# In-projection of two small attentions with rows normalised two steps ahead and stores waited for later, and two feed-forward layers with integer weights in one piece

**Profiler page.** The page is one execution under the profiler, slowest core; times in us unless marked ns, Lnnn a source line. Parts: engine busy times, 40 slices in busy tenths (PEclk is TensorE's granted clock), DMA queues, the critical chain, the costliest instruction groups (busy, mean ns, idle before and its releaser), DMA issues. The chain is left out here.

```text
span 4232.3 us, 57976 instructions
## 1 busy us (share of the span) xinstructions
PE 3425.0 (81%) x18424; PEld 2118.2 (50%) x18424; DVE 3110.3 (73%) x7117; ACT 2427.7 (57%) x4425; POOL 1280.9 (30%) x935
## 2 busy tenths in 40 slices
PE   4888888677937999999999978794699999657736
PEld 2555555565723545555555536573466666523314
DVE  4999999566855777777777735686488887678976
ACT  1888888445723656555565534572399998322103
POOL 1000000043422566566566653442000000024520
PEclk8999999788967999999999987897799999888868
DMA  3222221113436666766766611342322221100000
GB/s 114 49 51 51 51 34 23 31 47 115 141 94 82 89 84 85 91 85 85 89 87 84 88 24 43 106 141 80 112 35 38 48 45 21 27 18 8 5 29 26
DMA packets 217984, 270.20 MB, mean 64 GB/s; under 512 B 95903, under 2 KB 119903, under 8 KB 217556
## 3 DMA queue, kind: packets, MB, share of 16 engines
q1 hardware_dynamic: 207956, 245.51, 32.7%
q0 software_dynamic: 9728, 20.99, 1.4%
HBM read 105.52 MB, written 59.18 MB: 39 GB/s over the span
## 5 line engine op out<-in xcount | busy, mean ns | idle before, releaser
L1141 DVE TENSOR_REDUCE at_b_top<-ps 128x1 f32<-128x512 f32 x1024 | 662.1, 680 | 355.8 <-PE ps L901 354.6
L1030 ACT ACTIVATE at_b_e<-ps 128x512 f32<-128x512 f32 x1024 | 583.4, 598 | 475.5 <-PE ps L907 462.4
L573 ACT ACTIVATE at_a_e<-at_a_logits,at_a_neg_top 128x512 f32<-128x512 f32 x1024 | 656.1, 716 | 124.1 <-DVE at_a_neg_top L633 122.9
L800 POOL TENSOR_TENSOR at_b_e_pair<-at_b_e 128x1024 f32<-128x1024 f32 x256 | 603.8, 2379 | 403.2 <-PE ps L929 400.9
L497 PE MATMUL ps<-at_a_in_k,at_a_in_q 96*128 96x512 f32 x1024 | 477.4, 492 | 150.0 <-DVE at_a_clipped L601 117.1
L901 PE MATMUL ps<-at_b_k,at_b_q 96*128 96x512 f32 x1024 | 500.5, 492 | 41.8 <-DMA at_b_k<-at_b_k_hi 39.3
L566 ACT ACTIVATE at_a_eT<-ps 128x512 f32<-128x512 f32 x896 | 461.9, 589 | 0.8 <-PE ps L510 0.4
L907 PE MATMUL ps<-at_b_q,at_b_k 98*128 98x512 f32 x1024 | 427.0, 418 | 19.0 <-ACT at_b_e L1030 18.5
L629 DVE CUSTOM_DVE_ANT_0 at_a_logits<-ps,at_a_in_strip 128x512 f32<-128x512 f32 x512 | 340.5, 689 | 87.5 <-PE ps L497 35.5
L601 DVE TENSOR_SCALAR at_a_clipped<-ps 128x512 f32<-128x512 f32 x512 | 351.7, 687 | 25.2 <-PE ps L497 24.1
L497 PEld LDWEIGHTS ps<-at_a_in_k,at_a_in_q 96*128 96x128 f32 x1024 | 185.2, 190 | 361.8 <-DVE at_a_clipped L601 206.6
(11 more groups left out here) (334 smaller groups left out, 6439.3 us busy)
## 6 DMA issues: line engine op xcount, KB each, us to landing
moe_stage<-in_moe_w SPq DMA_DIRECT2D x46, 768.0 KB
at_b_q<-at_b_q_hi SPq DMA_DIRECT2D x128, 256.0 KB, 5.7
at_b_k<-at_b_k_hi SPq DMA_DIRECT2D x128, 256.0 KB, 7.5
at_b_q<-at_b_q_lo SPq DMA_DIRECT2D x64, 256.0 KB, 7.6
at_b_k<-at_b_k_lo SPq DMA_DIRECT2D x64, 256.0 KB, 7.9
slot_rows<-empty_slots SPq DMA_DIRECT2D x44, 288.0 KB, 5.1
moe_xg<-slot_rows SPq DMA_DIRECT2D x44, 288.0 KB
at_a_in_q<-q_hi SPq DMA_DIRECT2D x128, 64.0 KB
```

The source lines that it names most:

```text
L573: act.activation(e[:, j, qb, :], logits[:, j % 2, qb, :], ACT.Exp, bias=neg_top[:, j % 2, qb:qb + 1]).then_inc(exp_done, 1)
L800: pool.tensor_tensor(e_pair[:, j, :, :], e[r][:, j, 0:2, :], e[r][:, j, 2:4, :], ALU.add).then_inc(pair_done, 1)
L1030: act.activation(e[r][:, j, b, :], g.ps[:, ST_BANK + b % 2, :], ACT.Exp).then_inc(exp_done, 1)
L1141: dve.tensor_reduce(top[:, t, j, qb:qb + 1], g.ps[:, bank, :], AX_X, ALU.max).then_inc(max_done, 1)
```

**Starting point.**

- median of 3 runs: 4215.82 us (4208.86 to 4220.45)
- the profiled execution's own time: 4234.11 us
- its span, first to last instruction: 4232.3 us
- mean granted clock of TensorE: 0.912 of full
- busy: PE, DVE, ACT, POOL: 3425.0, 3110.3, 2427.7, 1280.9 us
- in_a0, first instruction to the attention's first: 24.3 to 93.8 us
- in_a1, the same: 2979.6 to 3047.3 us
- ffn5, first instruction to last statistics: 3630.3 to 3719.2 us
- ffn7, the same: 4130.5 to 4220.9 us

**Reference program.**

```python
def _dequant(w_int, dtype):
    return w_int.astype(dtype) * jnp.asarray(SCALE, dtype)      # SCALE = 1 / 127, w_int from -127 to 127
...
gate = jnp.einsum('bsd,hd->bsh', x, wg)                         # 128 -> 384
up = jnp.einsum('bsd,hd->bsh', x, wu)
h = jax.nn.silu(gate) * up
return jnp.einsum('bsh,dh->bsd', h, wd)                         # 384 -> 128
```

**Modification.** In `project_small`: DVE normalises batch n while q, k and v of batch n-2 are made (`xn` has two buffers, and the wait is for the transposes of n-2). PE's product of q waits for the `lo` of q of the batch before, that of k for the `lo` of k, and that of v for the copy of v, each for its own. PE waits for the weights, and folds them in a0, only after the first transposes. `hi` and `lo` lie in the attention's even `eT` buffer, and their semaphores `stored` belong to the attention's buffers. SP loads the first two stacks after the stores of batches 4 and 5. The phase ends without a wait for the stores; the attention waits for them, on SP in front of its steps, on ACT and DVE in front of the first copy into the even `eT`, that of group 2.

In the feed-forward layers `swiglu` is replaced by `integer_swiglu`. The integers, as they are, are rounded to float32r in one piece `w`, which holds them exactly; each product is two matmuls; 1/127 comes in as a factor in silu, in h and in the copy of the output. ACT normalises the rows (Identity with scale and shift) and copies the output; POOL takes `h_lo` of the middle chunk. The transposes of rows and of the output have a bank each.

```diff
@@ project_small @@
-        xn = ph.sb("xn", [P, TB, DM])
+        xn = [ph.sb(f"xn{r}", [P, TB, DM]) for r in range(2)]
...
-        hi = [ph.sb(f"hi{r}", [P, 2, S], F32R) for r in range(2)]
-        lo = [ph.sb(f"lo{r}", [P, 2, S], F32R) for r in range(2)]
+        hi, lo, stored = ahead.hi, ahead.lo, ahead.stored
...
-                        if n in (5, 6):
+                        if n in (4, 5):
...
-                for r in range(2):
-                    sp.wait_ge(stored[r], 16 * 4 * B // 2)
...
-                        wait(dve, xp_ready, st.n(0) - 1)
-                        normalise(dve, g.x_all, g.mean_var, g.rstd, st.n(0), xn, xn_done)
-                    if st.has(1):
-                        n, r = st.n(1), st.slot(1, 2)
+                        wait(dve, xp_ready, st.n(0) - 2)
+                        normalise(dve, g.x_all, g.mean_var, g.rstd, st.n(0), xn[st.slot(0, 2)], xn_done)
+                    if st.has(2):
+                        n, r = st.n(2), st.slot(2, 2)
...
-                pe.wait_ge(w_loaded, 16 * n_loads)
...
                         ins.then_inc(xp_ready, 1)
-                    if st.has(1):
-                        n = st.n(1)
+                        if st.n(1) == 1:
+                            pe.wait_ge(w_loaded, 16 * n_loads)
+                            if latent:
+                                fold()
+                    if st.has(2):
+                        n = st.n(2)
+                        x = xT[st.slot(2, 2)]
                         pe.wait_ge(xT_done, n)
+                        x_q = x if latent else xT_rev[st.slot(2, 2)]
+                        wait(pe, lo_done, 2 * (n - 1) - 1)
+                        pe.matmul(bank_q, q_w, x_q[:], start=True, stop=True).then_inc(proj_done, 1)
                         wait(pe, lo_done, 2 * (n - 1))
+                        pe.matmul(bank_k, k_w, x[:], start=True, stop=True).then_inc(proj_done, 1)
                         wait(pe, v_done, n - 1)
-                        x_q = x if latent else xT_rev[st.slot(1, 2)]
-                        pe.matmul(bank_q, q_w, x_q[:], start=True, stop=True).then_inc(proj_done, 1)
-                        pe.matmul(bank_k, k_w, x[:], start=True, stop=True).then_inc(proj_done, 1)
@@ attend_small @@
-        eT = [ph.sb(f"eT_{r}", [P, HG, TB, S]) for r in range(2)]
+        eT = [ahead.eT_even, ph.sb("eT_odd", [P, HG, TB, S])]
...
+                for r in range(2):
+                    sp.wait_ge(ahead.stored[r], 16 * 4 * B // 2)
                 run_steps(sp, NG, 4, step, U=B)
...
+                        if kb == 0 and j == 0 and n == 2:
+                            for ring in range(2):
+                                act.wait_ge(ahead.stored[ring], 16 * 4 * B // 2)
@@ integer_swiglu in place of swiglu @@
+                def two(bank, cols, hi, lo, start, stop):
+                    pe.matmul(bank, w[:, cols], hi, start=start, stop=False)
+                    return pe.matmul(bank, w[:, cols], lo, start=False, stop=stop)
...
+                for s in range(1, B + 4):
+                    if inside(s - 1):
+                        pe.wait_ge(x_lo_done, s - 1)
+                        if s - 1 == 1:
+                            pe.wait_ge(w_done, 1)
+                    for q in range(C):
+                        if inside(s - 1):
+                            gate_up(s - 1, q)
+                        n, c = (s - 1, q - 2) if q >= 2 else (s - 2, q + 1)
+                        if inside(n):
+                            down(n, c)
+                        if q == 1 and inside(s):
+                            turn_x(s)
+                        if q == 0 and inside(s - 3):
+                            turn_out(s - 3)
...
+                act.wait_ge(shift_done, 1)
+                normalise_on_act(1)
+                act.wait_ge(w_float, 1)
+                act.activation(w[:], stage_f[:], ACT.Copy).then_inc(w_done, 1)
...
+                for n in range(1, B + 1):
+                    pool.wait_ge(h_hi_done, nth(n, 1))
+                    pool.tensor_tensor(h_lo[:, 1, :], h[:, 1, :], h_hi[:, 1, :].bitcast(F32), ALU.subtract
+                                       ).then_inc(h_lo1_done, 1)
...
+                dve.wait_ge(w_loaded, 16)
+                dve.tensor_scalar(stage_f[:], stage[:], 1.0, None, ALU.mult).then_inc(w_float, 1)
...
+                            dve.scalar_tensor_tensor(h[:, q, :], g.ps[:, U_BANK + m % 2, :], SCALE, gate[:, m % 2, :],
+                                                     ALU.mult, ALU.mult).then_inc(h_done, 1)
```

More of the change, by code:

```diff
@@ L639, in copies @@
                             wait(dve, pv_done, n - 2)
+                        if j == 0 and n == 2:
+                            for ring in range(2):
+                                dve.wait_ge(ahead.stored[ring], 16 * 4 * B // 2)
                         dve.tensor_copy(eT[r][:, j, kb, :], g.ps[:, TR_BANK + kb, :]).then_inc(tr_read[kb], 1)
@@ L1973, in step @@
[L1973 to L1980 removed]
+                            act.activation(gate[:, m % 2, :], g.ps[:, G_BANK + m % 2, :], ACT.Silu, scale=SCALE
+                                           ).then_inc(gate_done, 1)
```

452 lines of the change are left out of this document (131 added, 321 removed).

**Predicted.** In ffn5 no engine is full; in in_a0 PE and DVE work in turn. Savings of 20 (in_a0), 18 (in_a1), 21 (ffn5) and 22.6 us (ffn7), 82 in all, take 4215.8 to 4134 us; range 4110 to 4162.

**Outcome.** The kernel now needs 1.7% less time.

The change runs in 4142.80 us (median of 4 runs, 4138.91 to 4144.54) beside 4213.99 for the kernel before (4 runs, 4208.86 to 4220.45): a ratio of 0.9829, with a 95% interval of 0.9812 to 0.9846. That is 71 us less, where the forecast had 82 (4134 us, range 4110 to 4162). The profiled execution took 4143.12 us, its span was 4141.2.

A forecast was written before the change was run, and what follows sets the result against it.

The forecast's parts named there:

- The case that was called likeliest: Whole program: all terms come as summed, 82 us less, 4134 us, own range 4120 to 4148; chance 0.58.
- Steps of 3.26 and 4.16: Projections: PE alone closes the loop, steps of 3.26 us in in_a0 instead of 5.4, 4.16 in in_a1 instead of 6.6.
- Stores: 4.5 us in in_a0 and 2.5 in in_a1: Projections: new waiting for stores at batches 7 and 8, 4.5 us in in_a0 and 2.5 in in_a1; bounds nothing to 9.
- The rival of stores that bind every step: Projections: stores of 1 MB each 3.3 us with stacks between make steps of 5.0 in both phases; 4158 us, chance 0.10.
- The removed wait, 7.3 and 4.4 us: Ends of the projections: SP no longer waits for the stores, 7.3 us less in in_a0 and 4.4 in in_a1.
- Step 7.05: Feed-forward layers: a step takes 7.05 us instead of 9.5, the sum of the loop over ACT.
- The loop goes over ACT.: Feed-forward step: the loop runs through ACT, with 6.0 us of work, then DVE's and PE's links; 7.05 us in all.
- the case of more gain: Feed-forward step falls to ACT's own work, 5.7 us with overlap, and the clock holds; 4112 us, chance 0.13.
- POOL's subtraction hidden, 1.29: Feed-forward step: POOL's subtraction takes 1.29 us and is done before PE's first gate and up product is far over.
- The slower rival: Feed-forward step: POOL's subtraction on the path, outweighing all gains from 8.8 us on; 4232 us at 9, chance 0.02.
- POOL and DVE in each other's way: Feed-forward layers: both slow each other, DVE loses some 1.5 us a step, the step is 8.6; 4155 us, chance 0.12.
- the rival of a low clock: PE stays at 1.2 GHz, a feed-forward step has 9.5 us of PE work, as long as before; 4206 us, chance 0.04.

The follow-up runs named there:

- the kernel with four slots: The changed kernel with four slots for hi and lo instead of two, and four semaphores for them; 4125.42 us, 0.9779 of the kernel before.
- the run with the late stacks: The changed kernel with the loads of both stacks moved behind the stores of batch 8, the two groups' stacks changing places; 4152.29 us, one run.

**Why the prediction was right, and where its sum failed.**

The case that was called likeliest is the one that came, and the time lies 9 us above its centre, inside its own range of 4120 to 4148. It lies so close partly by luck: the stores cost 15.5 us more than their two terms, and 8 us of caution at the clock and the steps made up for half of it. Step by step:

- *First q of in_a0 at 34.5.* 34.19. The second came 5.19 later (5.0 forecast).
- *Steps of 3.26 and 4.16.* 3.05 and 3.94. The sum took the v products at their row's length of 1.05 us, but the next transposes start 0.89 after them; the transposes' own row had 0.05 to spare. Over the steps that is 1.3 us in each phase.
- *4 us and 1.5 us for steps at the lower clock.* Not needed. From the second q of in_a0 to the sixth all products ran at 2.4 GHz. It fell back to 1.2 only at batch 8, behind 6.29 us of idle PE.
- *Stores: 4.5 us in in_a0 and 2.5 in in_a1.* **This is the term that failed.** Without a wait the last q would start at 34.19 + 5.19 + 6 x 3.05 - 0.44 = 57.2 (the last step has one set of transposes less; the kernel with four slots has it at 57.00). It starts at 64.95, 7.7 later, and from there the attention is 12.3 us away instead of 5.2 + 1.4 = 6.6. That is 13.4 us on the path, where the bounds given were nothing to 9. In in_a1 the seventh q starts at 2986.5 and the eighth would follow 2.6 later: 2993.5 - 2989.1 = 4.4, and 11.4 - 6.7 = 4.7, together 9.1. A part of both is the removed wait come back (next point). The place was right (batches 7 and 8); the size was read from how late stores landed and not from what was in their way. For the stack loads themselves the prediction has no price but 2.5 us of issuing; at the 50 GB/s of the run with the late stacks a group's six loads are nearly 8 us, about three times a batch's stores. The rival of stores that bind every step did not come, the steps stayed at 3.05 and 3.94.
- *The removed wait, 7.3 and 4.4 us.* 2.0 and 2.5 when it is put back. The step counted a wait as gone whose cause was still there. The cause, the transfers behind it, has to be worked off somewhere, and two slots made that happen inside the phase. With four slots the two phases come down by 9.0 and 8.9 us more: in_a0 is then 25.6 us under before, more than the 20 forecast.
- *The sum in in_a0.* Steps 1.3, clock 4.0 and the first q 0.3 better than forecast, second q 0.2 and stores 8.9 worse: 3.5, and 3.4 us are missing. In in_a1 stores 6.6 worse, clock 1.5, steps 1.3 and the second q 0.1 better: 3.7 of 3.8.
- *Feed-forward start, 2.9 us.* From the barrier to the first product 7.12 us instead of 10.09: 2.97.
- *Step 7.05.* 7.12. *Layer 60.7.* 60.70 in ffn5, from 3595.12 to 3655.82. The steps are right; that the layer agrees to the digit is luck. The second step (ACT has no output to copy in it yet) took 6.0 and not 7.05, the first 6.3 and not 6.6, and the end, from the start of the last step, took 12.8 and not 11.8. The two layers' terms, 43.6 us forecast and 43.9 measured, were read from the trace of before alone.
- *"The loop goes over ACT."* True of its links and its sum (which adds up to 7.0), but too short as a statement. Making POOL's share faster gained nothing (7.11 us); moving the normalisation from ACT to DVE lost (7.47), but filled DVE, so it says little of ACT. Two runs that changed only PE's order gained (6.69, then 5.7 to 5.8). ACT and PE waited for each other in turn, and ACT by itself became the bound at about 5.7, the figure that the case of more gain had.
- *POOL's subtraction hidden, 1.29.* 1.27 each. PE did wait 0.87 us for it, so it was not hidden in the sense of the prediction; it still cost nothing, as the run without it shows. The slower rival, this subtraction on the path, was nowhere near its point of 8.8 us.
- *POOL and DVE in each other's way.* Not in this kernel: with POOL at work DVE's statistics took 0.86 and without 0.87. The mechanism exists, though: 1.81 against 1.11 for the normalisation. The change keeps clear of it in these layers by normalising on ACT.
- *The clock.* 1.00 in the feed-forward layers with 0.82 of PE busy, 0.96 before; the rival of a low clock was wrong for them, though PE had fewer matmuls a step.

**What to carry to other kernels.**

When a wait at the end of a phase goes, ask what it waited for: transfers that are late stay late, and the wait turns up at the next place that needs their buffer. Price a DMA by the time in which it holds its engines, read from a stretch where nothing else moves, and not by its bytes. When two engines wait for each other in turn, moving work from one to a third changes little; look first whether the order of the other lets it do the awaited product before the product it waits for itself.
